# Experts two at a time in 64 slots each, and two running denominators in the past attention

## The diff under test

Experts go in seven pairs, 64 slots each, side by side in one 128-slot job. The gathered tokens become the stationary operand, 64 columns for either expert, and the weights stream through in 512 columns; the result is evicted, transposed and put through gelu. The tokens' shares go into the transposed selection, and the rows of all jobs add up in PSUM on top of the biases. Weights have four buffers each; two lie in buffers of the earlier stages, and their loads are issued before the expert stage begins, the biases after those. An expert with more than 64 tokens gets further jobs of 128 slots at the end. In the past attention there are two denominators in turn, the last of four steps goes to the sum on TensorE directly, and VectorE finishes the group before first.

```diff
@@ self_attention
-    LAG = 3
+    LAG = 2
-    den = own
+    dens = [own[:], tops[:].rearrange("p k (a b) q -> p (k a) b q", b=2)]
...
             sp.wait_ge(S["pmm"], 32)
...
+            sp.dma_start(wide.rearrange("p (t f) -> p t f", f=FF), w1v[0]).then_inc(w1_in[0], 16)
...
+            sp.wait_ge(S["gmm"], QT)
+            sp.wait_ge(S["left"], 1)
+            sp.dma_start(past[:], w1v[1]).then_inc(w1_in[0], 16)
...
+            for n in range(2):
+                sp.dma_start(rows[:, n * FT * D:(n + 1) * FT * D].rearrange("p (t c) -> p t c", c=D), w2v[n])\
+                  .then_inc(w2_in[0], 16)
...
             for g in range(NP * CT):
-                for c in range(1, STEPS):
+                if g:
+                    take(g - 1)
+                for c in range(1, STEPS - 1):
                     add(STEPS * g + c)
-                    if g and c == 1:
-                        take(g - 1)
...
             def sums(g):
...
+                for n, part in enumerate((dens[g % 2], last_step)):
+                    for k in range(2):
+                        for j in range(HG):
+                            last = pe.matmul(den_ps[HD * j:HD * (j + 1)], ones[:, 0:HD], part[:, j, k],
...
@@ experts, loads
             sp.dma_start(gw[:], a["gate_t"].rearrange("(t p) e -> p t e", p=P)).then_inc(S["gate_in"], 16)
-            for b in range(2):
-                sp.dma_start(w1[:, b], w1v[b]).then_inc(w1_in[b], 16)
-                sp.dma_start(w2[:, b], w2v[b]).then_inc(w2_in[b], 16)
             sp.dma_start(b1[:], a["b1_c"]).then_inc(S["b_in"], 16)
             sp.dma_start(b2[:], a["b2"]).then_inc(S["b_in"], 16)
...
+            for i in range(1, PAIRS):
+                wait(sp, S["up"], 2 * (i - 1))
+                for x in range(2):
+                    sp.dma_start(w1[2 * (i % 2) + x], w1v[2 * i + x]).then_inc(w1_in[i % 2], 16)
+                wait(sp, S["second"], i - 1)
+                for x in range(2):
+                    sp.dma_start(w2[2 * (i % 2) + x], w2v[2 * i + x]).then_inc(w2_in[i % 2], 16)
...
@@ experts, tensor
+            def first_product(n, halves):
                 pe.wait_ge(S["mine"], n + 1)
                 for s in range(2):
...
+                    for c in range(CT):
+                        for cols, weight in halves:
+                            last = pe.matmul(up[cols, s], mine[:, n % 2, c, cols], weight[:, c, s * D:(s + 1) * D],
+                                             start=c == 0, stop=c == CT - 1, skip_group_check=True,
+                                             tile_position=(0, cols.start))
                     last.then_inc(S["up"], 1)
...
+            def turn(n, s):
+                pe.wait_ge(S["raw1" if s else "raw0"], n + 1)
+                for f in range(4):
+                    last = pe.transpose(turned[:, s, f], raw[:, s * D + f * P:s * D + (f + 1) * P], ident[:])
+                last.then_inc(S["turn"], 1)
+
+            def second_product(n, halves):
+                for s in range(2):
+                    pe.wait_ge(S["gelu"], 2 * n + s + 1)
+                    for f in range(4 * s, 4 * s + 4):
+                        for cols, weight in halves:
+                            last = pe.matmul(y_ps[cols], hid[:, f, cols], weight[:, f], start=f == 0,
+                                             stop=f == FT - 1, skip_group_check=True, tile_position=(0, cols.start))
+                last.then_inc(S["second"], 1)
+
+            def scatter(n):
+                pe.wait_ge(S["y_out"], n + 1)
+                pe.wait_ge(S["from"], n + 1)
                 for m in range(QT):
...
+                    last = pe.matmul(down[:, m], from_place[:, n % 3, m * P:(m + 1) * P], y[:], start=False, stop=True,
+                                     skip_group_check=True)
+                last.then_inc(S["scattered"], 1)
...
+            for i in range(PAIRS):
+                pe.wait_ge(w1_in[i % 2], 32 * (i // 2 + 1))
+                first_product(i, halves_of(i, w1))
...
+                if i + 1 < PAIRS:
+                    gather(i + 1, (i + 1) % 2, PICKS * (i + 1) + PICKS // 2)
+                    pe.wait_ge(S["from"], i + 1)
+                    back(i + 1, (i + 1) % 2, PICKS * (i + 2))
+                turn(i, 0)
+                if i:
+                    scatter(i - 1)
+                if i + 1 < PAIRS:
+                    pe.wait_ge(S["from"], i + 2)
+                turn(i, 1)
...
+                pe.wait_ge(w2_in[i % 2], 32 * (i // 2 + 1))
+                second_product(i, halves_of(i, w2))
+            scatter(PAIRS - 1)
+
+            def further(n):
...
+                with pe.If(wanted(pe, n)):
...
+                    gather(job, job % 2, picks + QT)
+                    back(job, job % 2, picks + 2 * QT)
+                    pe.wait_ge(S["from"], job + 1)
+                    pe.wait_ge(x_in[n % 2], 32 * (n // 2 + 1))
+                    first_product(job, [(every, w1[2 + n % 2])])
+                    turn(job, 0)
+                    turn(job, 1)
+                    second_product(job, [(every, w2[2 + n % 2])])
+                    scatter(job)
+                    further(n + 1)
```

More of the change, by code:

```diff
@@ L1110, in sums @@
             def sums(g):
[L1112 to L1117, removed]
+                pe.wait_ge(S["added"], (STEPS - 2) * (g + 1))
+                last_step = ex[:, (STEPS * g + STEPS - 1) % RING_EX]
+                for n, part in enumerate((dens[g % 2], last_step)):
+                    for k in range(2):
+                        for j in range(HG):
+                            last = pe.matmul(den_ps[HD * j:HD * (j + 1)], ones[:, 0:HD], part[:, j, k],
+                                             start=n == 0 and k == 0, stop=True, skip_group_check=True,
+                                             tile_position=(0, HD * j))
                 last.then_inc(S["den"], 1)
@@ L1203, in _, with experts @@
                 last.then_inc(S["g_done"], 1)
+                pe.wait_ge(S["g_done"], 1)
             with pe.Else():
                 pe.nop()
[L1208 to L1218, removed]
+            pe.nop().then_inc(S["left"], 1)
+def experts(nc, mem, sem, a, ident, ones, xres, out, wr, past, rk, w1_in, w2_in):
+    HALF = P // 2
+    PAIRS = NE // 2
+    MORE = (2 * SQ) // (HALF + 1)
+    VE = 2 * NE
+    hidden = "p (t f) -> p t f"
+    w1 = [wr[:].rearrange("p t c -> p (t c)").rearrange(hidden, f=FF), past[:]]
+    w1 += [mem.sb(f"w1_{n}", [P, CT, FF])[:] for n in (2, 3)]
+    rows = rk[:].rearrange("p t k -> p (t k)")
+    w2 = [rows[:, n * FT * D:(n + 1) * FT * D].rearrange("p (t c) -> p t c", c=D) for n in range(2)]
+    w2 += [mem.sb(f"w2_{n}", [P, FT, D])[:] for n in (2, 3)]
     h = mem.sb("c_h", [P, QT, D])
@@ L1261, in experts, with wanted, expert_of @@
         "gate_in", "b_in", "iota", "dv", "hT", "hE", "logit", "nmax", "p", "share", "chosen", "counted", "over",
[L1262 to L1265, removed]
+        "extra", "sel", "gathered", "backed", "mine", "from", "y_out", "scattered", "shT", "shE",
+        "up", "raw0", "raw1", "turn", "gelu", "second", "out", "done")}
+    x_in = [sem(f"x_in{b}") for b in range(2)]
     w1v = a["w1"].rearrange("e (t p) f -> e p t f", p=P)
     w2v = a["w2"].rearrange("e (t p) f -> e p t f", p=P)
[L1268 to L1281, removed]
+    C_PLACE = 64
+    C_COUNT = C_PLACE + QT * NE
+    C_LIST = C_COUNT + 2
+    def wanted(eng, n):
+        return eng.value_load(extra[0:1, 2 * MORE + n:2 * MORE + n + 1], min_val=0, max_val=1)
+    def expert_of(eng, n):
+        return eng.value_load(extra[0:1, n:n + 1], min_val=0, max_val=NE - 1)
     with nc.Block() as block:
@@ L1342, in job @@
                     last.then_inc(S["gelu"], 1)
             def result(n):
-                act.wait_ge(S["y"], n + 1)
-                act.activation(y_hi[:], y[:], ACT.Copy).then_inc(S["y_hi"], 1)
-            def pair(i):
-                for b in range(2):
-                    e = 2 * i + b
-                    job(e, e, b)
-                    if not last_pair(i) or b == 0:
-                        own_tokens(e + 1, 1 - b)
-                    result(e)
-            own_tokens(0, 0)
-            pair(0)
@@ L1358, in _ @@
-            with act.Fori(1, PAIRS - 1) as i:
-                pair(i)
-            pair(PAIRS - 1)
-            for n, b, e, wanted in second_jobs(act):
-                with act.If(wanted):
-                    own_tokens(n, b)
-                    job(n, e, b)
-                    result(n)
+                act.wait_ge(S["second"], n + 1)
+                act.activation(y[:], y_ps[:], ACT.Copy).then_inc(S["y_out"], 1)
+            own_tokens(0, 0)
+            for i in range(PAIRS):
+                raw_half(i)
+                if i + 1 < PAIRS:
+                    own_tokens(i + 1, (i + 1) % 2)
+                gelu(i, [(slice(x * HALF, (x + 1) * HALF), slice(2 * i + x, 2 * i + x + 1)) for x in range(2)])
+                result(i)
@@ L1366, in _, with further @@
```

(210 more changed lines are left out.)

259 lines of the change are left out of this document (129 added, 130 removed).

## The computation

```python
x = x + xattn(ctx, ctx, layernorm(x), mask, ...)
# self attention, then attention of its output to the past states, and a gate between both
rscores = einsum('bhsd,pbhtd->pbhst', rq, rk) * SCALE
rctx = einsum('pbhst,pbhtd->pbhsd', softmax(rscores), rv)
recursive_output = merge_heads(rctx).mean(axis=0)
x = x + (output * (1 - gate) + recursive_output * gate)
# experts: the two best of 14 for each token
h = layernorm(x)                                  # 256 tokens
probs = softmax(h @ gate_w.T)
top2_p, top2_i = top_k(probs, 2)
w = top2_p / max(top2_p.sum(-1), 1e-10)
hh = gelu(einsum('nd,edf->nef', h, w1) + b1)      # w1: 14 x 512 x 1024
all_out = einsum('nef,efd->ned', hh, w2) + b2     # w2: 14 x 1024 x 512
x = x + clip(h + w[:, 0:1] * all_out[n, top2_i[:, 0]] + w[:, 1:2] * all_out[n, top2_i[:, 1]], -100, 100)
```

## Baseline

| | |
|---|---|
| time, median of 3 | 1581.72 us |
| profiled execution: time, span | 1580.77 us, 1579.0 us |
| mean granted TensorE clock | 0.955 |
| busy: PE, DVE, ACT | 1406.8, 1108.6, 1027.4 us |
| 1130 to 1230 us, PE busy | 79.4 of 100 us (15.64 + 17.52 + 15.04 + 16.21 + 15.01) |
| first `up` matmul starts, last scatter of the fifteenth job ends | 1290.7 us, 1568.8 us |

### Profiler output for the unedited kernel

How to read it: one execution, slowest core, us unless ns; L and a number is a source line. 1 busy time by engine, 2 the same in 40 slices (tenths; PEclk the granted TensorE clock), 3 DMA queues, 4 the chain that set the end, 5 groups by cost and what they waited for, 6 DMA issues and landing times. The chain is left out here.

```text
span 1579.0 us, 40725 instructions
## 1 busy us (share of the span) xinstructions
PE 1406.8 (89%) x16130; PEld 818.7 (52%) x16130; DVE 1108.6 (70%) x522; ACT 1027.4 (65%) x1439; POOL 23.0 (1%) x20
## 2 busy tenths in 40 slices
PE   5999999999998999999999948999877559999995
PEld 3555555555544555555555524546444256777764
DVE  4999999999998999999999962352387531111111
ACT  3999999999997999999999911120466011212210
POOL 2000000000000000000000000120000000000000
PEclk8999999999998999999999969999999859999997
DMA  6444444444443444444444404000100065667640
GB/s 235 139 149 149 149 149 148 144 146 147 149 150 114 145 149 144 146 149 149 149 148 144 137 2 154 27 27 0 54 1 2 2 217 209 253 229 261 251 179 15
DMA packets 99646, 209.82 MB, mean 133 GB/s; under 512 B 9598, under 2 KB 10110, under 8 KB 99596
## 3 DMA queue, kind: packets, MB, share of 16 engines
q1 hardware_dynamic: 99596, 209.12, 39.9%
HBM read 208.56 MB, written 0.52 MB: 132 GB/s over the span
## 5 line engine op out<-in xcount | busy, mean ns | idle before, releaser
L449 DVE TENSOR_TENSOR den<-den,probs 128x4096 f32<-128x4096 f32 x196 | 867.4, 4426 | 22.6 <-ACT probs L336 15.5
L336 ACT ACTIVATE probs<-sc_three,bias 128x1536 f32<-128x1536 f32 x392 | 607.6, 1550 | 0.0
L521 PE MATMUL sc_one<-qt,kt 32*128 32x256 f32 x1572 | 446.8, 403 | 51.4 <-ACT probs L334 47.5
L521 PE MATMUL sc_three<-qt,kt 32*128 32x256 f32 x4716 | 452.2, 403 | 0.0
L551 PE MATMUL acc<-probs,nat 128*32 128x256 f32 x6272 | 422.1, 387 | 7.7 <-DVE raw L466 6.1
L521 PEld LDWEIGHTS sc_one<-qt,kt 32*128 32x128 f32 x1572 | 262.9, 186 | 237.5 <-ACT probs L334 215.3
L334 ACT ACTIVATE probs<-sc_one,bias 128x512 f32<-128x512 f32 x392 | 272.4, 695 | 10.0 <-PE sc_three L521 9.9
L521 PEld LDWEIGHTS sc_three<-qt,kt 32*128 32x128 f32 x4716 | 278.6, 186 | 0.0
L551 PEld LDWEIGHTS acc<-probs,nat 128*32 128x32 f32 x6272 | 164.2, 109 | 206.6 <-issue 131.0
L1546 PEld LDWEIGHTS up<-mine,w 128*128 128x128 f32 x960 | 114.4, 199 | 9.0 <-issue 9.0
L1546 PE MATMUL up<-mine,w 128*128 128x128 f32 x960 | 114.8, 283 | 2.6 <-ACT mine L1332 1.8
(11 more groups left out here) (234 smaller groups left out, 911.0 us busy)
## 6 DMA issues: line engine op xcount, KB each, us to landing
w<-in_w SPq DMA_DIRECT2D x30, 2048.0 KB, 8.1
kt<-in_ctx_k SPq DMA_DIRECT2D x196, 256.0 KB, 2.6
nat<-in_ctx_v SPq DMA_DIRECT2D x196, 256.0 KB, 3.0
msk<-in_mask_c SPq DMA_DIRECT2D x66, 384.0 KB, 3.0
past<-in_past_t SPq DMA_DIRECT2D x1, 2048.0 KB, 17.1
past<-in_past_t SPq DMA_DIRECT2D x2, 1024.0 KB, 4.9
past<-in_wg SPq DMA_DIRECT2D x2, 1024.0 KB, 6.5
x_wo<-in_x_wo_t SPq DMA_DIRECT2D x1, 1024.0 KB, 7.9
```

The source lines that it names most:

```text
L336: act.activation(probs[:, u % SLOTS, 1:HG], three[:, u % 2], ACT.Exp, bias=bias[:, 1, at]).then_inc(S["exp"], 1)
L449: dve.tensor_tensor(into, into, probs[:, u % SLOTS:u % SLOTS + 2], ALU.add).then_inc(S["den"], 1)
L521: return pe.matmul(out, keys[rows], qt[rows, of], start=True, stop=True, tile_position=(HD * j, 0))
```

## Timing with the edit

Change in run time: -7.2%.

The kernel takes 1468.62 us (median of 4 runs, 1464.73 to 1470.33) against 1582.68 us; the ratio is 0.9279, 95% interval 0.9254 to 0.9303. The profiled execution took 1464.73 us, its span is 1462.8 us, the mean granted clock 0.97.

A forecast was written before the change was run, and what follows sets the result against it. TensorE, running fourteen expert jobs back to back, was taken to set the end. 1581 - 110 (pairs) + 24 (further jobs) - 7 (past attention 4, shorter end 3) = 1488 us, between 1455 and 1525.

The forecast's parts named there:

- one further job less or more: End of the expert stage: uncertainty in the count of overflow jobs, said to make most of the range 1455 to 1525 us.
- The price of a pair, 21 us: Expert stage: products, transposes, gathering, way back, scatter and some gelu waiting cost about 21 us a pair; seven make 147.
- 7.4 us for a product: Expert pairs: eight side-by-side matmul pairs of 512 columns, overlapping though not perfectly, estimated at 7.4 us per product.
- 1.8 for the transposes: Expert pairs: the transposes add 1.8 us to the cost of each pair.
- some waiting for gelu: Expert pairs: unsized waiting for gelu, counted within the about 21 us of a pair.
- The first product waited 9.23 us for the biases: Start of the expert stage: biases now go ahead of the bulk loads, so the 9.23 us wait should go.
- 12.7 (1278 instead of 1290.7): Start of the expert stage: with biases loaded earlier, the experts start at 1278 us, where they started at 1290.7 before.
- fewer additions against more sums on a busy TensorE: Past attention: a third fewer additions on VectorE, but more sums on a busy TensorE, perhaps minus 4 us.
- A second over 64: Further jobs: in so skewed a router a second expert probably overflows its 64 slots too, giving two further jobs for one.
- plus 24: End of the expert stage: two further jobs, some 26 us each, replace one of 28 us, giving back 24 us.
- about 22 us of loads: Expert weights: at 392 GB/s a pair of experts, 8.4 MB, needs about 22 us to load.
- 110 - 24 + 7: Whole sum: pairs save 110 us, further jobs give back 24, past attention saves 4 and the shorter end 3.

## Afterwards

### Why the prediction was right, and where its terms were off

The forecast was 1488 us, 94 us less than before; 1468.6 us were measured, inside the range of 1455 to 1525 us. The direction and the cause were right. Four terms of the sum were off and partly cancelled, and the range was mostly made for another one: it was to cover one further job less or more, and there the forecast held.

**Main cause: two column halves of TensorE work at the same time.** In the kernel before an expert cost 16.96 us of TensorE, however few of its slots were filled. Now a pair of experts, 64 slots each, costs 18.7 us; fourteen experts take 135.6 instead of 249.1 us, which is 113.5 of the 116.2 us by which the span shrank. That this is the overlap of the halves, and not the new form of the products, was shown by one run: with the same matmuls over all 128 columns, so that none could overlap, a product took 13.73 instead of 6.87 us, a pair 32.1 us, and the kernel 1561.7 us, 93 us more. Without the overlap the whole change would have been worth about 1%. So of the 113.5 us some 94 are the overlap (7 x (32.1 - 18.7)), 13 the new form of a pair (7 x (2 x 16.96 - 32.1)), and 7 the first and last jobs, which together took 11.7 us more than steady ones before and 4.7 us more after. The Trainium skill says of this ("TensorEngine Tiling (Array Packing)", Theoretical Speedup) that packing a dimension of at most 64, here the 64 columns of the stationary operand, gives up to twice the speed. The trace agrees: 13.73 / 6.87 is 2.00.

**The price of a pair, 21 us, was 2.3 us too high.** The prediction took 7.4 us for a product, 1.8 for the transposes and some waiting for gelu. Measured were 6.87 and 7.02 us, 0.88 us (twice 0.44), and between steady pairs no wait at all: the transposes and the scatter of the pair before fill the time of the evictions. Seven pairs: 16 us better than forecast. The 7.4 us came from groups of 32 columns in the past attention, 78 ns an instruction, which looked less than perfectly overlapped; but part of them ran at a lower clock after waits for VectorE. Once the waits were gone the same 512 instructions took 33.1 instead of 40.0 us, 65 ns each.

**"The first product waited 9.23 us for the biases" was misread.** The chain gives the length of the load, not what its absence would save. TensorE was gathering until 1287.9 us (timeline of TensorE before), and the load ended at 1289.96: about 2 us.

```profile
1287.26 0.63 PE L1525 MATMUL back_ps<-c_ident_r,to_place 128*128 128x128 f32 x2
```

With the biases issued first in the kernel before, the kernel took 1576.2 us, about 3 less. From the gate products to the first expert product the change saves 2.2 us. The prediction had counted 12.7 (1278 instead of 1290.7), 3.5 more than even the whole load, with no row for the rest.

**The past attention gave 13 us, not 4.** The prediction counted fewer additions against more sums on a busy TensorE. The rows say that TensorE was waiting there, not bound. The timeline of TensorE before, then after (in brackets the idle time ahead and who ended it):

```profile
1144.02 1.05 PE L1115 MATMUL b_bank<-b_own,ones 128*32 128x256 f32 x16
1144.99 1.15 PE L991 MATMUL b_bank<-qs,rk 32*128 32x256 f32 x16
1146.98 1.15 PE L991 MATMUL b_bank<-qs,rk 32*128 32x256 f32 x16 [0.84 <-ACT b_w L801]
1149.76 3.55 PE L1105 MATMUL b_bank<-b_w,rv 128*32 128x256 f32 x32 [1.64 <-DVE b_ct L922]
```

```profile
1147.56 1.05 PE L1138 MATMUL b_bank<-b_tops,ones 128*32 128x256 f32 x16
1148.42 1.05 PE L1138 MATMUL b_bank<-b_w,ones 128*32 128x256 f32 x16
1149.40 1.15 PE L1012 MATMUL b_bank<-qs,rk 32*128 32x256 f32 x16
1151.38 1.15 PE L1012 MATMUL b_bank<-qs,rk 32*128 32x256 f32 x16 [0.84 <-ACT b_w L820]
1152.46 1.93 PE L1126 MATMUL b_bank<-b_w,rv 128*32 128x256 f32 x32
```

Before, the values of a new group waited 1.64 us until VectorE had finished the old group, which it did only after the new group's first addition; and after some of these waits the same 32 instructions took 3.4 to 3.55 us instead of 1.93, in a stage with a granted clock of 0.90. After, VectorE finishes the old group first, the values wait for nothing, the clock is 0.98, and the extra 0.86 us of sums in a group are paid from time that was idle. The past attention's edits alone, put into the kernel before, brought 1566.9 us, 12 less. With the third addition given back to VectorE the changed kernel took 1473.5 us, some 5 us more, and the stage 7.1 us more, so about half hangs on that addition; with a single denominator it took 1468.3 us, so the second denominator does nothing: finishing the old group already waits for its sum. How the other half divides between the order and the shorter lag was not tried.

**The further jobs were right, in part by luck.** The gelu count of the kernel before told that one expert held over 128 tokens. A second over 64 was a guess that came true: two further jobs ran instead of one, 48.8 instead of 29.0 us, plus 19.8 where plus 24 was forecast. It was close. The reference, evaluated with its default inputs, sends 140, 75 and 64 tokens to its three fullest experts, which fits the jobs of both traces; with one token more the third would have cost a further job as well, some 24 us.

**Two things were not in the sum.** The past attention's first score came 4.1 us earlier. The change, in lines that its cut leaves out, lets ScalarE's first eviction wait for its own biases only; before, it waited for all loads of biases (timeline of ScalarE, before and after).

```profile
966.30 0.69 ACT L789 ACTIVATE rk<-b_bank,brk_c 128x512 f32<-128x512 f32 x1 [7.22 <-DMA row_bias<-in_bg]
```

```profile
959.83 0.69 ACT L805 ACTIVATE rk<-b_bank,brk_c 128x512 f32<-128x512 f32 x1 [1.49 <-PE b_bank L1047]
```

That wait makes up little of the 4.1 us, though. TensorE waited only 0.47 us for this eviction, and its first product took 6.35 us before and 3.67 after (timeline of TensorE, before and after):

```profile
956.78 6.35 PE L1026 MATMUL b_bank<-past,wr 128*128 128x512 f32 x8 [3.50 <-PEq L229]
...
967.04 3.70 PE L1026 MATMUL b_bank<-past,wr 128*128 128x512 f32 x8 [0.47 <-ACT rk L789]
```

```profile
956.05 3.67 PE L1047 MATMUL b_bank<-past,wr 128*128 128x512 f32 x8 [3.50 <-PEq L232]
...
963.00 3.60 PE L1047 MATMUL b_bank<-past,wr 128*128 128x512 f32 x8
```

From 956 to 959 us the granted clock was 0.50 (1.2 GHz) before and 1.00 (2.4 GHz) after; in both TensorE had idled 3.50 us just ahead. That is not the change's doing, for either length came with either self attention: 6.34 us in the changed kernel with the pairs over all 128 columns, 3.67 us in the kernel before with the expert biases issued first. So some 2.7 of the 4.1 us are the clock of the execution, 0.7 an earlier end of cross attention, and about 0.5 the wait. In that kernel with the biases first, where the clock was up and the wait still there, TensorE waited 2.90 us for the eviction; so by estimate the earlier eviction is worth from 0.5 to 3 us, as the clock falls out.

And a pair needs about 22 us of loads by the prediction's own number, more than the 18.7 us that it takes. That did not cost anything: the first pair was loaded ahead, and when the last pair's weights came some 3 us of the lead were left. It had shrunk by over 2 us a pair, so, by estimate, one or two pairs more and the loads would set the end.

Summed: the forecast took 93 us away (110 - 24 + 7). Better by 16 were the pairs, by 9 the past attention, by 4 the earlier start and by 4 the further jobs, worse by about 10 the biases; that makes 116, and the spans of the two profiled executions differ by 116.2.

### What to carry to other kernels

Where a job fills at most half of the slots of a matmul, make its rows the stationary operand and put two jobs side by side in column halves, issuing their matmuls in turn: here that halved the products' time exactly. Price a wait by what would end it next and not by its length, and call an engine busy only after its idle times in that very stage have been read. When the products get twice as fast, hold their time against the loads' again: here 18.7 us stood against about 21 us (8.39 MB at 398 GB/s), and only loads issued ahead hid it.

### What the runs showed of the hardware

Matmuls of different column halves do not have to alternate to overlap. With all of one half issued before the other, instructions of the second half started among the last four of the first (the later product's at 1328.16 us, the earlier one's at 1328.53 us), and a pair took 27.4 us, not the 32.1 us of the run that forbade it. The Trainium skill ("TensorE: Matmul & The Clock Gate", The mechanism) says that matmuls start and end in program order. The starts in this trace differ from that, and the pair's time fits the trace. The ends of matmuls in these traces are modelled, so only the starts and the pair's time are evidence.

The loads reached 398 GB/s over 40 us while TensorE was busy without a gap.
